# Gated slot attention in pairs of chunks: logits ahead of the next pair's projections, softmax and mask ahead of the next pair's gates

## The chip, the cores and the metric

One core of a Trainium2 chip runs the whole program in one launch. The metric is device microseconds of one execution. Five engines work beside each other, each in the order of its own program, and hand over by semaphores: TensorE (PE), VectorE (DVE), ScalarE (ACT), GpSimd (POOL) and SyncE (SP).

## The reference

Two sequences of 1024 tokens with 128 features pass through four residual steps: gated slot attention, a mixture of experts, a diagonal state space layer, and the same mixture of experts once more. The change touches only the first step, in which the routing of the first mixture of experts is interleaved. Cut to that:

```python
q = _swish((x @ Wq).reshape(b, t, H, K)); k = _swish((x @ Wk).reshape(b, t, H, K))
v = (x @ Wv).reshape(b, t, H, V)
f = jax.nn.log_sigmoid((x @ Wf).reshape(b, t, H, M)) / GATE_LOGIT_NORMALIZER
s = 1.0 - jnp.exp(f)
def step(carry, inp):                       # over the tokens
    hk, hv = carry
    q_t, k_t, v_t, s_t, g_t = inp
    ge = jnp.exp(g_t)
    hk = hk * ge[:, :, None, :] + k_t[..., :, None] * s_t[..., None, :]
    logits = jnp.einsum('bhk,bhkm->bhm', q_t * scale, hk)
    p = jax.nn.softmax(logits, axis=-1)
    hv = hv * ge[..., :, None] + s_t[..., :, None] * v_t[..., None, :]
    o_t = jnp.einsum('bhm,bhmv->bhv', p, hv)
    return ((hk, hv), o_t)
...
o = o * jax.lax.rsqrt(jnp.mean(o * o, axis=-1, keepdims=True) + NORM_EPS) * g_norm_w
x = x + o.reshape(b, t, H * V) @ Wo         # B, T, D = 2, 1024, 128; H, K, V, M = 4, 32, 32, 64
logits = jnp.einsum('bsd,de->bse', layernorm(x), router_w) + router_b
topk_scores, topk_idx = jax.lax.top_k(logits, 2)
```

## The kernel before

The recurrence is worked out in chunks of 64 tokens; two chunks of both sequences make a pair, and eight pairs follow each other (`over_pairs`; pairs 1 and 2 and the last are written out, the others are a loop body of two). Each engine has a function `body(n)` that lists, in program order, what it does for pair n. That order is written by hand and is the only thing that sets the order of the work: each step waits on semaphores of the steps it needs, and what stands behind a waiting step on the same engine waits with it.

While pair n is in its softmax and output, its `body` also holds two other strands: the projections, gates and decays of pair n+1, and the routing of pair n-1 (`r.` steps: norm, router logits, top two experts, ranks in each expert's list, the slots for GpSimd's scatter).

The steps that the change and the prediction name, with their lines in the kernel before:

- TensorE: `state_transposed` (L842), x transposes (L784), `raw_logits` (L873: query with the carried state; L878: the part within the pair, two blocks of 64 rows), `project` (L793, rows) and `project_transposed` (L801), `r.tensor_transposed` (L545), `r.tensor_logits` (L552), `weights_transposed` (L891, ahead of it `keep_busy`, L434), `gate_sums` (L811), `weights_by_slots` (L901), `r.tensor_ranks` (L559, L561), `outputs_of_states` (L911), `span_sums` (L818), `outputs_of_pair` (L921), `slots_transposed` (L850), `attend` (L829), `o_transposed` (L931), `updates` (L861), `project_out` (L937).
- VectorE: `gates_and_values` (L1003, L1007), `softmax_in` (L1080 to L1085), `softplus` (L1031), `cap_sigmoids` (L1013), `softmax_out` (L1091, L1093), `gated` (L1019 to L1026), `r.vector_choose` (L586 to L615), `mask_b` (L1097), `r.vector_place` (L620 to L633), `slots` (L1036), the output's norm (L1103 to L1111).
- ScalarE: copies of the transposed states (L1228), `exps` (L1179, L1182), `r.scalar_transposed` (L572), `exps_transposed` (L1186), `log1` (L1208), `probabilities` (L1238), `sigmoids` (L1202, L1204), `weights_transposed` (L1245), `decays` (L1213 to L1217), `span_decays` (L1222), `spread_q` (L1194), `squares` (L1251).

`keep_busy` multiplies a constant with itself into a bank that the weights' transposes overwrite at once: five products of 256 columns (ten instructions), whose results nobody reads.

## Time and profile before

| | |
|---|---|
| median of 3 runs | 559.95 us (559.51 to 562.1) |
| profiled execution, its own time | 558.13 us |
| its span, first to last instruction | 556.2 us |
| mean granted TensorE clock | 0.797 |
| busy: PE, PEld, DVE, ACT, POOL | 432.2, 373.4, 374.5, 225.4, 182.1 us |
| eight attention pairs | 34.2 to 239.1 us of the span |

PE is TensorE's matmuls, PEld its weight loads. A granted clock of 1.00 is 2.4 GHz, 0.50 is 1.2 GHz. In a stretch (A:B, us from the span's start) the columns are its length, then the busy time and number of instructions of each engine, the clock, and the DMA's share and rate. In a list of instructions the columns are start, duration of the group, engine, line, operation, result<-operands, shape and count; in square brackets how long the engine had been idle before, and who released it. An f32 matmul of the program is two instructions of the list.

### The profile page before, as it was taken

What the parts mean: (1) busy time and instruction counts of PE and PEld (TensorE: products, weight loads), DVE (VectorE), ACT (ScalarE), POOL (GpSimd) and SP (SyncE); (2) the same over time, 40 slices, a digit from 0 to 9 for tenths busy, and PEclk for the clock granted to TensorE, in tenths of its full rate; (3) what the DMA queues carried; (4) which work ended last, traced back from release to release, by engine and by line L of the source; (5) the groups of instructions that cost most, each with busy time, mean ns of one, the idle gap of its engine ahead of it and who ended that gap; (6) DMA issues with size and microseconds to landing.
All of it is one profiled execution on the core that took longest, in us unless ns stands there. A gap on an engine that the chain in (4) does not pass through costs nothing.

```text
span 556.2 us, 12912 instructions
## 1 busy us (share of the span) xinstructions
PE 432.2 (78%) x3429; PEld 373.4 (67%) x3429; DVE 374.5 (67%) x1565; ACT 225.4 (41%) x624; POOL 182.1 (33%) x235
## 2 busy tenths in 40 slices
PE   0588988989898989743999992688878509999960
PEld 0366776868686868632999992466766408999960
DVE  4437757575757574653788894688887555888863
ACT  1536535252525252222667761111111005777730
POOL 4799020202020202121354552014323422455440
PEclk9979979696969796955999997555565558999985
DMA  7940000000000000002222213200000022222218
GB/s 156 315 100 2 1 20 2 20 2 21 1 20 0 19 0 19 7 29 68 59 67 71 71 57 109 68 5 30 25 19 21 32 68 57 70 67 67 71 38 227
DMA packets 41044, 29.23 MB, mean 53 GB/s; under 512 B 5936, under 2 KB 37456, under 8 KB 41008
## 3 DMA queue, kind: packets, MB, share of 16 engines
q1 hardware_dynamic: 30336, 16.66, 11.9%
q0 software_dynamic: 4544, 9.38, 4.7%
q10 hardware_dynamic: 6128, 2.76, 1.9%
q8 instruction: 16, 0.26, 0.2%
q14 instruction: 20, 0.16, 0.1%
HBM read 16.23 MB, written 12.55 MB: 52 GB/s over the span
## 4 chain that ended last, share of the span: by engine, by line
PE 58%; DVE 20%; issue 7%; ACT 6%; DMA 5%; POOL 1%; DVEq 1%; ACTq 0%; SPq 0%; POOLq 0%
PE banks L1460 13%; PE banks L1470 12%; PE banks L793 3%; PE banks L921 3%; PE banks L911 3%; PE banks L829 2%; PE banks L818 2%; PE banks L873 2%; PE banks L861 2%; PE banks L1452 2%; DMA results<-expert_results 2%; PE banks L1645 2%; PE banks L1644 2%; DMA x_rows<-in_L_attn_a_x_dram 2%; PE banks L878 1%
## 5 line engine op out<-in xcount | busy, mean ns | idle before, releaser
L639 POOL DMA_INDIRECT expert_inputs<-ro_rows,ro_slots x64 | 63.7, 996 | 247.4 <-DVE ro_slots L633 232.8
L1439 POOL DMA_INDIRECT expert_results<-ex_y,ex_to x78 | 75.4, 967 | 98.5 <-DVE ex_y L1516 88.0
L1460 PE MATMUL banks<-ex_x_t,ex_w_of_tile 128*128 128x128 f32 x624 | 86.1, 283 | 1.4 <-ACT ex_x_t L1547 1.4
L1470 PE MATMUL banks<-ex_w_of_tile,ex_h 128*128 128x128 f32 x624 | 83.7, 278 | 0.9 <-DVE ex_h L1497 0.9
L1460 PEld LDWEIGHTS banks<-ex_x_t,ex_w_of_tile 128*128 128x128 f32 x624 | 78.8, 198 | 2.8 <-ACT ex_x_t L1547 2.8
L1470 PEld LDWEIGHTS banks<-ex_w_of_tile,ex_h 128*128 128x128 f32 x624 | 76.6, 194 | 1.5 <-issue 1.2
L1551 ACT COPY ex_w_of_tile<-w 128x512 f32 x78 | 48.2, 619 | 15.6 <-DVE plan L688 15.6
L1497 DVE TENSOR_SCALAR ex_h<-banks,b 128x128 f32<-128x128 f32 x156 | 46.7, 340 | 7.6 <-PE banks L1460 7.6
L1559 ACT ACTIVATE ex_h<-banks,b 128x128 f32<-128x128 f32 x156 | 48.3, 360 | 2.3 <-PE banks L1460 2.3
L1547 ACT COPY ex_x_t<-banks 128x128 f32<-128x128 f32 x78 | 20.7, 266 | 54.0 <-PE banks L1452 54.0
L1452 PE MATMUL banks<-const,ex_x_in 128*128 128x128 f32 x78 | 22.1, 283 | 24.0 <-issue 12.5
L1508 DVE COPY ex_w_of_tile<-w 128x512 f32 x78 | 36.0, 462 | 2.0 <-issue 1.2
L1513 DVE TENSOR_TENSOR ex_y_raw<-banks,b_all 128x128 f32<-128x128 f32 x78 | 22.6, 290 | 10.6 <-PE banks L1470 5.2
L1452 PEld LDWEIGHTS banks<-const,ex_x_in 128*128 128x128 f32 x78 | 11.5, 148 | 24.3 <-issue 24.3
L1504 DVE COPY ex_where<-ex_x_in 128x2 f32<-128x2 f32 x78 | 13.1, 168 | 19.6 <-issue 10.1
L1516 DVE TENSOR_SCALAR ex_y<-ex_y_raw,ex_where 128x128 f32<-128x128 f32 x78 | 26.0, 333 | 0.1
L1105 DVE TENSOR_REDUCE at_mean_squares<-at_squares 128x8 f32<-128x256 f32 x8 | 3.4, 420 | 30.3 <-ACT at_squares L1251 30.3
L873 PEld LDWEIGHTS banks<-at_state_k_t,q_t 128*128 128x128 f32 x128 | 16.1, 191 | 7.4 <-issue 5.3
L434 PE MATMUL banks<-const 128*128 128x256 f32 x80 | 19.3, 388 | 0.0
L1643 PE MATMUL banks<-out_x,sp_x_t 128*128 128x128 f32 x32 | 11.3, 457 | 9.4 <-DVE at_table_product L1740 9.4
L873 PE MATMUL banks<-at_state_k_t,q_t 128*128 128x64 f32 x128 | 16.8, 275 | 2.0 <-ACT at_state_k_t L1228 1.5
L534 DVE TENSOR_SCALAR ro_rows<-x_rows,ro_ln_mv,ro_ln_rstd 128x256 f32<-128x256 f32 (+1 forms) x32 | 11.8, 411 | 9.8 <-ACT ro_ln_rstd L528 9.8
(256 smaller groups left out, 918.6 us busy)
## 6 DMA issues: line engine op xcount, KB each, us to landing
ex_x_in<-expert_inputs SPq DMA_DIRECT2D x78, 65.0 KB
w<-in_L_ffn_W_dram SPq DMA_DIRECT2D x1, 2048.0 KB, 9.2
w<-in_L_ffn_W_dram SPq DMA_DIRECT2D x8, 256.0 KB, 7.2
results<-expert_results SPq DMA_DIRECT2D x6, 256.0 KB, 4.7
expert_results<-ex_y,ex_to POOLq DMA_INDIRECT x78, 2.2
expert_inputs<-zero_rows SPq DMA_DIRECT2D x2, 520.0 KB, 9.5
expert_inputs<-ro_rows,ro_slots POOLq DMA_INDIRECT x64, 2.4
results<-expert_results SPq DMA_DIRECT2D x2, 512.0 KB, 6.3
```

The lines of the kernel that those rows point to most:

```text
L639: self.nc.gpsimd.indirect_dma_start(rows_out[:, :], bass.IndirectOffsetOnAxis(ap=self.slots[n.par][:, 2 * u + k:2 * u + k + 1], axis=0), s ...
L873: pe.matmul(e_ps[:, at:at + M], q_t[n.par][:, u, e, h // 2, :], sk_sb[u][:, M * e:M * e + M], start=(u == 0 and h == 0), stop=False, skip_ ...
L1439: nc.gpsimd.indirect_dma_start(rows_out[:, :], bass.IndirectOffsetOnAxis(ap=to[j][:], axis=0), y[j][:], None).then_inc(stored[j], 16)
L1452: pe.transpose(x_ps[j % 2][:, 0:P], x_in[j][:, 0:D], m.c["ident"]).then_inc(s.x_t_ps, 1)
L1460: mm = pe.matmul(h_ps[j % 2][f // 2][:, P * (f % 2):P * (f % 2) + P], w1[j % GROUP][:, P * f:P * f + P], x_t[j % 2][:], start=True, stop=True)
L1470: mm = pe.matmul(y_ps[j % 2][:, 0:D], h[j % 2][:, f, :], w2[j][:, D * f:D * f + D], start=(f == 0), stop=(f == FB - 1))
L1497: ins = nc.vector.tensor_scalar(h[j % 2][:, f, :], h_ps[j % 2][1][:, P * (f % 2):P * (f % 2) + P], m.b1[:, bass.ds(owner * FB + f, 1)], 0. ...
L1508: nc.vector.tensor_copy(w2[j % GROUP][:], m.w2[:, bass.ds(owner * FF, FF)]).then_inc(s.w2, 1)
L1513: nc.vector.tensor_tensor(y_raw[j][:], y_ps[j % 2][:, 0:D], m.b2[:, bass.ds(owner * D, D)], ALU.add).then_inc(s.y_raw, 1)
L1516: nc.vector.tensor_scalar(y[j][:], y_raw[j][:], where[j][:, 1:2], None, ALU.mult).then_inc(s.y, 1)
L1551: nc.scalar.copy(w1[j % GROUP][:], m.w1[:, bass.ds(owner * FF, FF)]).then_inc(s.w1, 1)
L1559: ins = nc.scalar.activation(h[j % 2][:, f, :], h_ps[j % 2][0][:, P * (f % 2):P * (f % 2) + P], ACT.Relu, bias=m.b1[:, bass.ds(owner * FB ...
```

## The change

On TensorE, `raw_logits` is split: the pair's own products (`logits_of_pair`) come first, then those with the even and the odd state, and only then the projection of the next pair. `keep_busy` is gone. `weights_by_slots` stands ahead of `gate_sums`, the ranks behind `outputs_of_states`, and `span_sums` behind `outputs_of_pair`. On VectorE softmax stands ahead of the next pair's gates and values, and the mask ahead of the choice; `gated` goes behind the choice. On ScalarE `probabilities` moves ahead of the next pair's `exps`, and the copy of the transposed weights ahead of `log1` and `sigmoids`.

```diff
--- before.py
+++ after.py
@@ -425,13 +425,6 @@
     act.wait_ge(s.late_pe, 2)
     nc.scalar.copy(m.out_cos[:], m.bank[1][:, 0:128])
     nc.scalar.copy(m.out_sin[:], m.bank[1][:, 128:256]).then_inc(s.late_act, 1)
-
-
-def keep_busy(pe, m, bank, products):
-
-
-    for _ in range(products):
-        pe.matmul(bank[:, 0:256], m.c["ident"], m.const[:, 0:256], start=True, stop=True)
 
 
 def chunk_rows(m, n, u):
@@ -861,29 +854,26 @@
                     mm = pe.matmul(out, slot[n.par][:, u, M * h:M * h + M], kv[n.par][:, u, h], start=True, stop=True)
             mm.then_inc(s.u_ps, 1)
 
-        def raw_logits(n, u):
-            if u == 0:
-                wait(pe, s.sq, n.n)
-                wait(pe, s.on, n.n)
-                wait(pe, s.a_sb, n.n + 1)
+        def logits_of_pair(n):
+            for u in range(2):
+                for b in range(B):
+                    for h in range(H):
+                        rows, at = slice(64 * b, 64 * b + 64), 256 * u + M * h
+                        pe.matmul(e_ps[rows, at:at + M], a_sb[rows, u, h % 2, h // 2, :],
+                                  slot[n.par][rows, u, M * h:M * h + M], start=(u == 0 and h == 0), stop=False,
+                                  skip_group_check=True)
+
+        def logits_of_state(n, u):
             wait(pe, s.sk_sb, n.n * 2 + u + 1)
-
             for h in range(H):
                 at, e = 256 * u + M * h, h % 2
-                pe.matmul(e_ps[:, at:at + M], q_t[n.par][:, u, e, h // 2, :], sk_sb[u][:, M * e:M * e + M],
-                          start=(u == 0 and h == 0), stop=False, skip_group_check=True)
-            for b in range(B):
-                for h in range(H):
-                    rows, at = slice(64 * b, 64 * b + 64), 256 * u + M * h
-                    mm = pe.matmul(e_ps[rows, at:at + M], a_sb[rows, u, h % 2, h // 2, :],
-                                   slot[n.par][rows, u, M * h:M * h + M], start=False, stop=True,
-                                   skip_group_check=True)
+                mm = pe.matmul(e_ps[:, at:at + M], q_t[n.par][:, u, e, h // 2, :], sk_sb[u][:, M * e:M * e + M],
+                               start=False, stop=True, skip_group_check=True)
             if u == 1:
                 mm.then_inc(s.r_ps, 1)
 
         def weights_transposed(n):
             wait(pe, s.st_sb, n.n + 1)
-            keep_busy(pe, m, f_ps, 5)
             wait(pe, s.pw, n.n + 1)
             for u in range(2):
                 for p in range(2):
@@ -939,14 +929,18 @@
 
         def body(n):
 
+            wait(pe, s.sq, n.n)
+            wait(pe, s.on, n.n)
+            wait(pe, s.a_sb, n.n + 1)
             state_transposed(n, 0)
+            logits_of_pair(n)
+            logits_of_state(n, 0)
+            state_transposed(n, 1)
             if not is_last(n):
                 x_transposed(n.step(1))
-            raw_logits(n, 0)
-            state_transposed(n, 1)
+            logits_of_state(n, 1)
             if not is_last(n):
                 project(n.step(1))
-            raw_logits(n, 1)
             wait(pe, s.sk_sb, n.n * 2 + 2)
             if not is_first(n):
                 r.tensor_transposed(pe, n.step(-1))
@@ -955,17 +949,16 @@
             if not is_first(n):
                 r.tensor_logits(pe, n.step(-1))
             weights_transposed(n)
+            weights_by_slots(n)
             if not is_last(n):
                 gate_sums(n.step(1))
-            weights_by_slots(n)
+            outputs_of_states(n, parts[:-1])
             if not is_first(n):
                 r.tensor_ranks(pe, n.step(-1))
-            outputs_of_states(n, parts[:-1])
+            outputs_of_pair(n)
             if not is_last(n):
                 wait(pe, r.s.moved, n.n)
                 span_sums(n.step(1))
-            outputs_of_pair(n)
-            if not is_last(n):
                 slots_transposed(n.step(1))
                 attend(n.step(1))
             o_transposed(n)
@@ -1127,18 +1120,17 @@
                 residual(n.step(-1))
                 r.vector_norm(dve, n.step(-1), s.x1)
                 r.vector_normed(dve, n.step(-1))
+            softmax_in(n)
+            softmax_out(n)
             if not is_last(n):
                 gates_and_values(n.step(1))
-            softmax_in(n)
-            if not is_last(n):
+                cap_sigmoids(n.step(1))
                 softplus(n.step(1))
-                cap_sigmoids(n.step(1))
-            softmax_out(n)
-            if not is_last(n):
-                gated(n.step(1))
+            mask_b(n)
             if not is_first(n):
                 r.vector_choose(dve, n.step(-1))
-            mask_b(n)
+            if not is_last(n):
+                gated(n.step(1))
             if not is_first(n):
                 r.vector_place(dve, n.step(-1))
             if not is_last(n):
@@ -1266,23 +1258,22 @@
 
         def body(n):
             state_transposed(n, 0)
+            state_transposed(n, 1)
             if not is_last(n):
                 x_transposed(n.step(1))
-            state_transposed(n, 1)
             if not is_first(n):
                 r.scalar_norm(act, n.step(-1))
+            probabilities(n)
             if not is_last(n):
                 exps(n.step(1))
             if not is_first(n):
                 r.scalar_transposed(act, n.step(-1))
             if not is_last(n):
                 exps_transposed(n.step(1))
+            weights_transposed(n)
+            if not is_last(n):
                 log1(n.step(1))
-            probabilities(n)
-            if not is_last(n):
                 sigmoids(n.step(1))
-            weights_transposed(n)
-            if not is_last(n):
                 decays(n.step(1))
             if not is_first(n):
                 r.scalar_margin(act, n.step(-1))
```

The order on TensorE from the projection of the next pair to the ranks, in a loop body, before (q_t, kv and slot are operands of the pair; `ro_` names belong to the routing of the pair before; a line of dots stands for further products of the row above it):

```order
L793 MATMUL banks<-w_zkv,at_x_t 128x512 [waits at_k_ready,at_x1,at_soft,at_x_t]
...
L873 MATMUL banks<-at_state_k_t,q_t 128x64 [waits at_sk_sb]
...
L878 MATMUL banks<-at_slot,at_a_masked 64x64 x8
L545 MATMUL banks<-const,ro_rows 128x128 [waits ro_xn,at_sk_sb]
...
L801 MATMUL banks<-at_x_t,w_qk 64x128 [waits at_a_sb]
...
L552 MATMUL banks<-w_router,ro_x_t 128x8 [waits ro_x_t]
...
L434 MATMUL banks<-const 128x256 [waits at_st_sb]
...
L891 MATMUL banks<-const,at_weights 128x128 [waits at_pw]
...
L811 MATMUL banks<-at_softplus,const 128x256 [waits at_x_t,at_soft]
...
L901 MATMUL banks<-weights_t,at_slot_t 64x128 [waits at_t1,at_pt_sb]
...
L559 MATMUL banks<-ro_before,const 128x24 [waits ro_marked]
```

And now, from the first logits on:

```order
L862 MATMUL banks<-at_slot,at_a_masked 64x64 x16
L870 MATMUL banks<-at_state_k_t,q_t 128x64 [waits at_sk_sb]
...
L835 MATMUL banks<-const,at_state_odd 128x128 [waits at_sk_sb,at_st1]
L777 MATMUL banks<-const,at_xn 128x128 [waits at_decays,at_xn]
...
L870 MATMUL banks<-at_state_k_t,q_t 128x64 [waits at_sk_sb]
...
L786 MATMUL banks<-w_zkv,at_x_t 128x512 [waits at_k_ready,at_x1,at_soft,at_x_t]
...
L538 MATMUL banks<-const,ro_rows 128x128 [waits ro_xn,at_sk_sb]
...
L794 MATMUL banks<-at_x_t,w_qk 64x128 [waits at_a_sb]
...
L545 MATMUL banks<-w_router,ro_x_t 128x8 [waits ro_x_t]
...
L881 MATMUL banks<-const,at_weights 128x128 [waits at_pw,at_st_sb]
...
L891 MATMUL banks<-weights_t,at_slot_t 64x128 [waits at_t1,at_pt_sb]
...
L804 MATMUL banks<-at_softplus,const 128x256 [waits at_x_t,at_soft]
```

What moved: all logits stand ahead of L786 (the projection, L793 before), nothing stands between the router's logits and the weights' transposes, and L891 (`weights_by_slots`, L901 before) follows these at once, with the gate sums behind it.

The order on ScalarE from the next pair's exponentials to the copies of the transposed weights, before:

```order
L1179 ACTIVATE at_exp_kqk<-banks 128x256 [waits at_sig,at_z_ps]
L1182 ACTIVATE at_exp_z<-banks 128x512 [waits at_soft]
L572 COPY ro_x_t<-banks 128x256 [waits ro_x_t_ps]
L1186 ACTIVATE at_exp_kqk<-banks 128x512 [waits at_qk_ps]
L1208 ACTIVATE at_exp_z<-at_exp_z 128x512 [waits at_capped]
L1238 ACTIVATE at_probs<-at_logits 128x512 [waits at_pw,at_shifted]
L1202 ACTIVATE at_sigmoid<-at_exp_kqk 128x768 [waits at_kt_ready,at_sig_sum]
...
L1245 COPY weights_t<-banks 64x4x128 [waits at_o_ps,at_pt_ps]
```

And now:

```order
L1230 ACTIVATE at_probs<-at_logits 128x512 [waits at_pw,at_shifted]
L1171 ACTIVATE at_exp_kqk<-banks 128x256 [waits at_sig,at_z_ps]
L1174 ACTIVATE at_exp_z<-banks 128x512 [waits at_soft]
L565 COPY ro_x_t<-banks 128x256 [waits ro_x_t_ps]
L1178 ACTIVATE at_exp_kqk<-banks 128x512 [waits at_qk_ps]
L1237 COPY weights_t<-banks 64x4x128 [waits at_o_ps,at_pt_ps]
...
L1200 ACTIVATE at_exp_z<-at_exp_z 128x512 [waits at_capped]
L1194 ACTIVATE at_sigmoid<-at_exp_kqk 128x768 [waits at_kt_ready,at_sig_sum]
```

The exponentials of the next pair and the copy ro_x_t, which the router's logits on TensorE wait for, stand behind the probabilities, which wait for VectorE's shifted logits; the log and the sigmoids stand behind the copies of the weights.

The order on VectorE from the first step behind the shifted logits to the place, before:

```order
L1031 SCALAR_TENSOR_TENSOR at_softplus<-banks,at_exp_z 128x512 [waits at_log1]
L1013 TENSOR_SCALAR at_exp_kqk<-at_exp_kqk 128x768 [waits at_exp_kqk]
L1091 TENSOR_TENSOR at_weights<-at_probs,at_e_plus 128x512 [waits at_probs]
L1093 TENSOR_REDUCE at_sums<-at_probs 128x8
L1019 TENSOR_TENSOR kv<-banks,at_sigmoid 64x8x32 [waits at_sig]
...
L1024 SCALAR_TENSOR_TENSOR at_q_raw<-banks,at_sigmoid 128x256 [waits at_q_spread]
...
L586 TENSOR_TENSOR ro_logits<-banks,b_router 128x16 [waits ro_logits_ps]
...
L1097 TENSOR_TENSOR at_b_masked<-banks,const 128x512 [waits at_b_ps]
L620 TENSOR_TENSOR ro_place<-banks,next_slot 128x16 [waits ro_rank_ps]
```

And now:

```order
L1084 TENSOR_TENSOR at_weights<-at_probs,at_e_plus 128x512 [waits at_probs]
L1086 TENSOR_REDUCE at_sums<-at_probs 128x8
L996 TENSOR_SCALAR at_exp_z<-at_exp_z 128x512 [waits at_exp_z]
...
L1006 TENSOR_SCALAR at_exp_kqk<-at_exp_kqk 128x768 [waits at_exp_kqk]
L1024 SCALAR_TENSOR_TENSOR at_softplus<-banks,at_exp_z 128x512 [waits at_log1]
L1090 TENSOR_TENSOR at_b_masked<-banks,const 128x512 [waits at_b_ps]
L579 TENSOR_TENSOR ro_logits<-banks,b_router 128x16 [waits ro_logits_ps]
...
L1012 TENSOR_TENSOR kv<-banks,at_sigmoid 64x8x32 [waits at_sig]
...
L1017 SCALAR_TENSOR_TENSOR at_q_raw<-banks,at_sigmoid 128x256 [waits at_q_spread]
...
L613 TENSOR_TENSOR ro_place<-banks,next_slot 128x16 [waits ro_rank_ps]
```

L1090 (the mask, L1097 before) went ahead of the choice (L579, L586 before), and `gated` (L1012 to L1019) from ahead of the choice to the place between choice and L613.

## Rows read from the trace of the kernel before

**Rows 1.** The page: the chain that ended last, by engine, share of the span.
```profile
PE 58%; DVE 20%; issue 7%; ACT 6%; DMA 5%; POOL 1%; DVEq 1%; ACTq 0%; SPq 0%; POOLq 0%
```

**Rows 2.** Stretches: pair 0, pairs 1 to 6, pair 4, pair 7 to its output.
```profile
34.22:56.39 22.17, 19.41 (x222) 15.89 (x221) 14.08 (x30) 11.25 (x25) 20.34 (x19) 1.00 0.01 2
56.39:219.59 163.20, 149.22 (x1382) 122.87 (x1381) 103.89 (x377) 72.19 (x174) 23.67 (x24) 0.83 0.03 11
138.06:165.71 27.65, 25.35 (x232) 21.16 (x231) 17.40 (x64) 12.01 (x29) 3.86 (x4) 0.81 0.04 11
219.59:239.06 19.47, 13.83 (x162) 11.40 (x161) 11.55 (x51) 5.22 (x17) 3.87 (x4) 0.99 0.04 12
```

**Rows 3.** Stretches of pair 4: up to the weights' transposes, to the ranks, behind them.
```profile
146.20:149.80 3.60, 3.39 (x19) 2.74 (x19) 3.09 (x6) 2.98 (x5) 0.00 (x0) 1.00 0.00 0
149.80:153.30 3.50, 1.62 (x19) 0.97 (x17) 3.09 (x18) 2.95 (x7) 0.00 (x0) 1.00 0.02 5
153.30:163.50 10.20, 10.13 (x94) 9.55 (x96) 4.12 (x19) 2.94 (x9) 3.86 (x4) 0.50 0.08 26
```

**Rows 4.** Timeline of TensorE in pair 4.
```profile
139.73 0.96 PE L878 MATMUL banks<-at_slot,at_a_masked 64*64 64x64 f32 x16
...
140.79 1.88 PE L793 MATMUL banks<-w_zkv,at_x_t 128*128 128x512 f32 x4
...
144.70 1.09 PE L801 MATMUL banks<-at_x_t,w_qk 128*64 128x128 f32 x16
...
146.19 2.40 PE L434 MATMUL banks<-const 128*128 128x256 f32 x10
...
148.80 0.66 PE L891 MATMUL banks<-const,at_weights 128*128 128x128 f32 x4 [0.21 <-DVE at_weights L1091]
...
149.29 1.03 PE L811 MATMUL banks<-at_softplus,const 128*128 128x256 f32 x4
...
151.01 1.09 PE L901 MATMUL banks<-weights_t,at_slot_t 128*64 128x128 f32 x16 [0.69 <-ACT weights_t L1245]
...
153.37 0.62 PE L559 MATMUL banks<-ro_before,const 128*128 128x24 f32 x2 [1.27 <-DVE ro_before L606]
...
156.47 1.87 PE L818 MATMUL banks<-const,at_softplus 128*128 128x4 f32 x8
...
158.63 2.42 PE L921 MATMUL banks<-kv,at_b_masked 64*64 64x32 f32 x32
...
162.02 1.82 PE L829 MATMUL banks<-q_t,at_k_t 128*64 128x128 f32 x16
```

**Rows 5.** Timeline of TensorE in pair 0, the same lines at full clock.
```profile
49.47 1.06 PE L818 MATMUL banks<-const,at_softplus 128*128 128x4 f32 x8
...
50.69 1.43 PE L921 MATMUL banks<-kv,at_b_masked 64*64 64x32 f32 x32
...
52.64 1.09 PE L829 MATMUL banks<-q_t,at_k_t 128*64 128x128 f32 x16
```

**Rows 6.** Timeline of VectorE in pair 4.
```profile
144.83 0.69 DVE L1080 TENSOR_TENSOR at_logits<-banks,at_e_plus 128x512 f32<-128x512 f32 x1
...
148.06 0.69 DVE L1091 TENSOR_TENSOR at_weights<-at_probs,at_e_plus 128x512 f32<-128x512 f32 x1
...
149.93 0.86 DVE L1019 TENSOR_TENSOR kv<-banks,at_sigmoid 64x256 f32<-64x256 f32 x2 [0.59 <-ACT at_sigmoid L1204]
...
151.49 0.16 DVE L586 TENSOR_TENSOR ro_logits<-banks,b_router 128x16 f32<-128x16 f32 x1
...
162.63 0.42 DVE L1111 TENSOR_TENSOR at_o_normed<-banks,at_o_rstd 128x256 f32<-128x256 f32 x1
```

**Rows 7.** Timeline of ScalarE in pair 4.
```profile
149.80 1.15 ACT L1245 COPY weights_t<-banks 64x512 f32<-64x512 f32 x2
...
158.46 1.62 ACT L1194 COPY q_t<-at_q_raw 32x256 f32<-32x256 f32 x4
...
161.08 0.38 ACT L1251 ACTIVATE at_squares<-banks 128x256 f32<-128x256 f32 x1 [1.00 <-PE banks L921]
```

More of the change, by code:

```diff
@@ L1129, in body @@
                 r.vector_normed(dve, n.step(-1))
+            softmax_in(n)
+            softmax_out(n)
             if not is_last(n):
                 gates_and_values(n.step(1))
-            softmax_in(n)
-            if not is_last(n):
+                cap_sigmoids(n.step(1))
                 softplus(n.step(1))
-                cap_sigmoids(n.step(1))
-            softmax_out(n)
+            mask_b(n)
+            if not is_first(n):
+                r.vector_choose(dve, n.step(-1))
             if not is_last(n):
                 gated(n.step(1))
-            if not is_first(n):
-                r.vector_choose(dve, n.step(-1))
-            mask_b(n)
             if not is_first(n):
@@ L1279, in body @@
                 exps_transposed(n.step(1))
-                log1(n.step(1))
-            probabilities(n)
-            if not is_last(n):
-                sigmoids(n.step(1))
             weights_transposed(n)
             if not is_last(n):
+                log1(n.step(1))
+                sigmoids(n.step(1))
                 decays(n.step(1))
```

## The prediction

> **What bounds the kernel now.** I read the chain of waits first, then the stretches by pair, then the instructions of one pair. The chain is TensorE's for more than half of the span, with VectorE second [rows 1]: a hand-over chain, not one busy engine. The attention part is eight pairs of chunks; pairs 1 to 6 take 163.20 us together, 27.2 each, at a mean granted clock of 0.83, while pair 0 (22.17) and pair 7 stand at 1.00 and 0.99; pair 4, which I work in, took 27.65 [rows 2]. The reader is to see in this that the clock is part of the bound. Its place shows in one pair: full clock up to 153.3, then 10.2 us at 0.50, that is 1.2 instead of 2.4 GHz, in which TensorE is busy nearly all the time [rows 3]. What it did before it fell: 3.39 of 3.60 us busy up to 149.80, with the ten L434 instructions (`keep_busy`) in there, and then only 1.62 of 3.50 us [rows 3, 4].
>
> Inside pair 4 (start 138.06): logits, projections and the filler run to 148.8, the weights' transposes wait for VectorE's L1091, L901 waits for ScalarE's L1245, L559 waits 1.27 us for the router's choice, and from there to the end of L829 (163.84), behind which the o transposes follow, TensorE is the path at half clock [rows 4, 6, 7]. The same lines cost at full clock, in pair 0: span sums 1.06 for 1.87, L921 1.43 for 2.42, L829 1.09 for 1.82 [rows 5, 4]. So the exposed half-clock stretch costs about 0.8 + 1.0 + 0.8 + 0.9 (L911, doubled like its neighbours) = 3.5 us per pair.
>
> **The change, step by step, in the frame of pair 4.** I keep the durations of the rows and take starts from the new order.
>
> 1. Logits. The pair's sixteen L878 products stand first (two blocks of 0.9, L878 139.73 to L842 behind it [rows 4]) and cover ScalarE's copy; state products (about 1.0 each), odd state and x transposes follow. All logits are there at about 142.7. Now they are at 144.4, and VectorE takes them at 144.83 because it sits in the next pair's gates first [rows 6]. In the new order VectorE is held by the router's normed rows until 143.0, since ScalarE's router norm comes behind one more copy (0.6 later). Softmax in starts at 143.0 instead of 144.83: 1.8 earlier. Three steps of 0.72 (0.69 each and the hand-over) and ScalarE's exponential, of the same size, follow; the weights product is ready at 146.5 where it was 148.75: 2.2 earlier, as softplus and cap no longer stand between.
>
> 2. Cover. The projection (1.73) runs 142.6 to 144.3 and the transposed one to 145.7, both inside the softmax wait, at no cost. But the router's logits now wait for ScalarE: its copy stands behind the probabilities and the two exponentials, and is there at 146.9. Router logits 0.45, weights' transposes 147.35 to 148.0, ScalarE's two copies (1.15 [rows 7]) to 149.2, L901 from 149.25. So L901 starts 1.75 us earlier than 151.01. From 145.7 to 149.25 TensorE has some 1.1 us of small work where it now has 3.4 in a like stretch [rows 3]: the filler (2.4 us, L434 [rows 4]) is gone and nothing of like size is in its place.
>
> 3. Behind it. Gates, values, cap and softplus on VectorE run 147.0 to 150.4, with a wait for ScalarE's log, which now stands behind its copies. Gate sums follow L901: to 151.5 at full clock. The mask, which stood behind the choice, is at 150.4 to 151.05, and the choice (1.88 from L586's start to L559's, which waits for it [rows 6, 4]) gives its marks at 152.8 instead of 153.3. L911 (1.2) lies in front, so ranks no longer wait long: 152.8 to 153.85. Then come L921 and the rest (1.6 full, 2.7 half).
>
> 4. What is late next. `gated` (1.56 from L1019 to L586 [rows 6]) now stands behind the choice, 153.6 to 155.2, and the place behind that: `moved` at 155.55. The span sums wait for it and, being placed after the outputs, hold back ScalarE: span decays, then the four L1194 copies (1.62), then squares [rows 7]. From squares' start to the normed rows' end is 1.97 (161.08 to 163.05 [rows 6, 7]).
>
> At full clock: span sums 155.6 to 156.6, spread to 158.3, squares 158.2, normed 160.2, o transposes at 160.2 for 163.8: 3.6 earlier, a pair of 24.1. The old order at full clock would have them at 163.8 less the 3.5 from above, 160.3: the new order gains next to nothing by itself at full clock; it gains by hiding half-clock work.
>
> **The clock decides**, and the rows give three cases.
> - A: the fall comes at about 155, with 10.2 us at half clock as in [rows 3]. Outputs to 156.6, span sums (1.87) to 158.4, spread to 160.1, L829 (1.82) and normed rows both to 162.0: 1.75 earlier. The stretch now reaches over the updates and a part of the projection out, which cost 1.0 more. Pair: 27.65 - 1.75 + 1.0 = 26.9.
> - C: the fall comes at 147 to 148, in the thin stretch of step 2, and holds. L891 ends 148.4, copies 149.6, L901 (doubled, 1.9) 151.5, gate sums (2.0) 153.5, L911 (2.1) 155.6, ranks 156.6, outputs 159.3, span sums 161.1, spread 162.9, L829 and normed rows 164.8: 1.0 later than now; updates and projection out at half clock add 1.6. Pair: 30.3.
> - B: it falls there, comes back in the gate sums and falls again in the outputs: C less 2.2 for gate sums, L911 and ranks at full clock: 28.1.
>
> L901 and the gate sums stand nowhere in the trace at half clock; their bounds are 1.0 (no fall) and twice that, and I take twice, by L829's ratio. L878 at half clock would lie between 1.8 and 3.6 for the sixteen; I take 1.8, as the clock should be back by then.
>
> **Sum.** Pairs 1 to 6, likeliest: three as A, one C, two B: 80.7 + 30.3 + 56.2 = 167.2, which is +4.0 on 163.2. Pair 0 keeps full clock today; without the filler it lies between -0.75 (full clock) and +2.4 (L901, gate sums and a part of the outputs at half): I take +1.5. Pair 7 has no projections to put in the wait: logits 0.6 earlier, but the mask (behind L901) now stands ahead of the choice, so the ranks, which followed L901 at once, come some 2.4 later; at full clock +0.8, at half clock +3.5: I take +2.2. The expert and space parts are untouched. Together +7.7. The profiled execution took 558.13 (span 556.2 and 1.9 around it), so 565.8; its median of three is 559.95, 1.8 above, so 567.6: I say 568.
>
> **A rule beside it.** TensorE stays at 1.00 through idle pieces of 0.21 and 0.69 us and falls after 0.69 and 1.27 in one stretch [rows 3, 4]. The Trainium skill, "TensorE: Matmul & The Clock Gate", section "A second HAM failure mode: psum-queue depth-cycling", says that short idles between groups of matmuls, if frequent, are enough to make the clock oscillate, and it speaks against this change. By it every pair would be B or C, which is rival 1 below; by the rows' mixture the sum is the one above.
>
> **Rivals.** My forecast (the mixture, some 563 to 573) gets 0.42.
> - 1. The clock falls in the thin stretch of every pair: six pairs at the mean of B and C, 29.2, are +12.0; pair 0 +2.4, pair 7 +3.5: 576 by the profiled time, 578 by the median. For it: step 2's thin stretch is in each pair. Against: the projections end just before and the gate sums just behind it. 0.20.
> - 2. Faster: the fall comes late or hardly at all, since L901, gate sums and L911 now stand close together where a 1.27 us wait was. The pair is then between 24.1 and A, 25.3: 6 x -1.9 = -11.4, pair 0 -0.75, pair 7 +0.8: 547 by the profiled time, 549 by the median. It decides if the granted clock is full from 147 to 155 in most pairs and again from 162. Against it: small outputs and span sums are still the work ahead of every fall. 0.20.
> - 3. It does not pay and does not cost: every pair as A (161.4, -1.8), pair 0 -0.75, pair 7 +0.8: 556.4, or 558 by the median. 0.18.
>
> A measurement of this kernel tells about 0.5% (2.8 us) from no change. Faster 0.20 (rival 2), same 0.18 (rival 3), slower 0.62 (forecast and rival 1). The range reaches from inside rival 2 to rival 1: 553 to 578; the forecast's own is 563 to 573.
>
> **What would show it.** Right: the logits product at 5.0 us after a pair's start instead of 6.8, L901's successor 1.7 earlier, router logits waiting for the copy of ro_x_t, 1.1 us idle on either side of the weights' transposes, TensorE at 0.50 in pair 0 and in pair 7, longer pairs wherever the gate sums last 2 us, and squares behind the q copies. Wrong: a mean clock of pairs 1 to 6 at or above 0.83, pairs under 26.5 us; or a softmax that doesn't start earlier, because the router's norm is later than I take it.

## The result, and the profile after

The changed kernel took 563.21 us (median of 7 runs, 562.54 to 565.8) and the kernel before, on the same chip, 560.31 (7 runs, 559.38 to 563.46): a ratio of 1.0067, interval 1.0037 to 1.0096. It is slower, as forecast, but by 0.7%, not by the 1.4% of 568 us. The profiled execution took 564.04 us, its span 562.0. Ratios are of fast runs alone; two kernels below, the old order with early span sums and the one with `gated` back and early span sums, had one run each in a slower state, which only their medians include.

Stretches of the kernel after, in the columns of [rows 2]: pair 0, pairs 1 to 6 together, pairs 2, 3 and 4, and pair 7.
```profile
33.95:58.43 24.48, 19.94 (x213) 15.72 (x211) 14.62 (x32) 11.14 (x25) 21.17 (x19) 0.83 0.01 2
58.43:223.45 165.02, 139.86 (x1321) 111.48 (x1321) 104.25 (x377) 70.30 (x174) 23.52 (x24) 0.79 0.03 11
85.61:111.53 25.92, 21.16 (x222) 16.84 (x221) 17.81 (x66) 11.70 (x29) 3.88 (x4) 0.87 0.04 12
111.53:141.63 30.10, 26.44 (x221) 21.42 (x221) 17.47 (x64) 11.74 (x29) 3.87 (x4) 0.67 0.03 10
141.63:168.85 27.22, 22.94 (x222) 18.23 (x221) 17.46 (x64) 11.70 (x29) 3.88 (x4) 0.81 0.03 10
223.45:246.31 22.86, 14.62 (x152) 12.33 (x151) 11.21 (x49) 5.11 (x17) 3.87 (x4) 0.72 0.03 10
```
Against [rows 2], pair 0 is 2.3 us longer, pairs 1 to 6 together 1.8 and pair 7 3.4, 7.5 in all; the whole span is only 5.8 longer (562.0 - 556.2), so the rest of it, which the change doesn't touch, is 1.7 shorter. The six pairs are one of 25.92, one of 30.10 and four of 27.2 to 27.4, of which pair 4 is one.

TensorE in pair 4, as in [rows 4]. L881 are the weights' transposes, L891 the weights by slots, L804 the gate sums, L911 the outputs of the pair, L811 the span sums, L822 `attend`.
```profile
141.63 0.42 PE L835 MATMUL banks<-const,at_state_even 128*128 128x128 f32 x1
...
146.16 1.94 PE L786 MATMUL banks<-w_zkv,at_x_t 128*128 128x512 f32 x4
...
150.45 0.61 PE L545 MATMUL banks<-w_router,ro_x_t 128*128 128x8 f32 x4 [1.12 <-ACT ro_x_t L565]
150.92 0.63 PE L881 MATMUL banks<-const,at_weights 128*128 128x128 f32 x4
152.82 1.98 PE L891 MATMUL banks<-weights_t,at_slot_t 128*64 128x128 f32 x16 [1.26 <-ACT weights_t L1237]
154.72 1.78 PE L804 MATMUL banks<-at_softplus,const 128*128 128x256 f32 x4
...
158.46 1.43 PE L911 MATMUL banks<-kv,at_b_masked 64*64 64x32 f32 x32
160.39 1.06 PE L811 MATMUL banks<-const,at_softplus 128*128 128x4 f32 x8 [0.51 <-DVE next_slot L616]
161.59 0.66 PE L843 MATMUL banks<-const,at_slot 128*128 128x128 f32 x4
163.34 1.97 PE L822 MATMUL banks<-q_t,at_k_t 128*64 128x128 f32 x16 [1.09 <-ACT q_t L1186]
```
The same pair in stretches:
```profile
149.80:152.90 3.10, 1.19 (x10) 0.95 (x12) 2.55 (x6) 2.37 (x6) 0.00 (x0) 0.96 0.00 0
152.90:156.00 3.10, 3.10 (x19) 2.59 (x20) 1.72 (x6) 2.61 (x4) 0.00 (x0) 0.50 0.00 0
...
158.40:161.50 3.10, 2.54 (x42) 2.30 (x41) 2.95 (x13) 0.02 (x1) 0.00 (x0) 1.00 0.00 0
...
163.40:168.80 5.40, 5.37 (x38) 4.34 (x39) 3.41 (x11) 1.46 (x5) 2.50 (x3) 0.50 0.11 38
```
and behind the thin stretch of pair 6, then of pair 2:
```profile
207.50:210.60 3.10, 3.10 (x19) 2.59 (x20) 1.73 (x6) 2.60 (x4) 0.00 (x0) 0.50 0.00 0
...
96.90:100.00 3.10, 2.81 (x47) 2.19 (x42) 2.66 (x15) 3.04 (x6) 0.00 (x0) 1.00 0.00 0
```
Pair 2 is the one of six in which the clock stands there. The reader is to see two falls in pair 4: one behind the thin stretch (1.19 of 3.10 us busy), where L891 and L804 run at 0.50, then full clock again for outputs and span sums, and a second fall in `attend`'s wait. VectorE at the logits, the mask (L1090) and around the span sums, then ScalarE:
```profile
146.58 0.68 DVE L1073 TENSOR_TENSOR at_logits<-banks,at_e_plus 128x512 f32<-128x512 f32 x1
...
154.84 0.69 DVE L1090 TENSOR_TENSOR at_b_masked<-banks,const 128x512 f32<-128x512 f32 x1 [0.70 <-PE banks L891]
...
159.31 0.42 DVE L1017 SCALAR_TENSOR_TENSOR at_q_raw<-banks,at_sigmoid 128x256 f32<-128x256 f32 x1
...
160.18 0.16 DVE L616 TENSOR_TENSOR next_slot<-next_slot,banks 128x8 f32<-128x8 f32 x1
```
```profile
161.48 0.18 ACT L1214 ACTIVATE at_span_decays<-banks 128x16 f32<-128x16 f32 x1 [3.77 <-PE banks L811]
161.56 1.63 ACT L1186 COPY q_t<-at_q_raw 32x256 f32<-32x256 f32 x4
163.22 0.38 ACT L1243 ACTIVATE at_squares<-banks 128x256 f32<-128x256 f32 x1
```
The raw queries are there at 159.73 (159.31 + 0.42), but ScalarE, idle for 3.77 us, stands in front of the span decays, which wait for the span sums, which wait for `moved` (the end of L616). Only behind them do the copies of the queries start, 1.83 us late, and behind these the squares. The kernel before had the copies waiting too, but not this loss. In pair 4:
```profile
150.82 0.42 DVE L1024 SCALAR_TENSOR_TENSOR at_q_raw<-banks,at_sigmoid 128x256 f32<-128x256 f32 x1
...
154.70 0.16 DVE L623 TENSOR_TENSOR next_slot<-next_slot,banks 128x8 f32<-128x8 f32 x1
```
Its raw queries were ready at 151.24 and copied from 158.46, but the squares then waited 1.00 us more, for the outputs L921 [rows 7]. The update of the slots had ended at 154.86, and the span sums came at 156.47 [rows 4]: they waited for TensorE's own work at half clock.

### The profile page after: what moved, and what is told of

It is laid out like the page before. It is cut to its first block, busy times and chain, and to the rows that moved or that the text cites. A ratio compares the mean times of both kernels' runs of the same rounds, so it can differ in the third digit from the quotient of the medians.

```text
span 562.0 us, 12756 instructions
## 1 busy us (share of the span) xinstructions
PE 424.1 (75%) x3349; PEld 362.5 (65%) x3349; DVE 375.0 (67%) x1565; ACT 223.4 (40%) x624; POOL 182.5 (32%) x235
## 4 chain that ended last, share of the span: by engine, by line
PE 57%; DVE 18%; issue 10%; ACT 8%; DMA 5%; POOL 1%; DVEq 1%; ACTq 0%; SPq 0%; POOLq 0%
PE banks L1451 13%; PE banks L1461 12%; PE banks L854 2%; PE banks L862 2%; PE banks L822 2%; PE banks L891 2%; ACT q_t L1186 2%; PE banks L804 2%; PE banks L870 2%; PE banks L1443 2%; PE banks L811 2%; DMA results<-expert_results 2%; PE banks L927 2%; DMA x_rows<-in_L_attn_a_x_dram 2%; PE banks L1636 2%
## 5 line engine op out<-in xcount | busy, mean ns | idle before, releaser
L545 PEld LDWEIGHTS banks<-w_router,ro_x_t 128*128 128x128 f32 x64 | 12.0, 265 | 18.9 <-ACT ro_x_t L565 18.9
L545 PE MATMUL banks<-w_router,ro_x_t 128*128 128x8 f32 x64 | 13.5, 320 | 13.8 <-ACT ro_x_t L565 13.8
L822 PE MATMUL banks<-q_t,at_k_t 128*64 128x128 f32 x128 | 15.8, 425 | 8.9 <-ACT q_t L1186 8.9
L891 PE MATMUL banks<-weights_t,at_slot_t 128*64 128x128 f32 x128 | 13.5, 378 | 10.1 <-ACT weights_t L1237 10.1
L1220 ACT COPY at_state_k_t<-banks 128x128 f32<-128x128 f32 x16 | 4.3, 266 | 40.3 <-PE banks L835 40.3
```

Of the source, the lines that this page charges most:

```text
L545: mm = pe.matmul(bank[:, E * u:E * u + E], self.x_t[:, u, :], m.w_router[:], start=True, stop=True)
L822: mm = pe.matmul(qk_ps[64 * b:64 * b + 64, at:at + 128].rearrange("j (p t) -> j p t", p=2), k_t[n.par][:, e, u, :], q_t[n.par][:, u, e, :, ...
```

## The experiments

Each ratio is to the kernel before in the same session; its median moved between sessions (559.51, 559.72, 559.42 and 556.81 us), so the ratios are what to compare. The last three columns are lengths in us in the one profiled execution of each, from one start of the even state's transpose to the next, and for pair 7 to the start of L392 behind it.

| kernel | median us | ratio, interval | pair 0 | 1 to 6 | pair 7 |
|---|---|---|---|---|---|
| before | 560.31 | 1 | 22.17 | 163.20 | 19.49 |
| after | 563.21 | 1.0067, 1.0037 to 1.0096 | 24.48 | 165.02 | 22.86 |
| before, no filler | 562.06 | 1.0073, 1.0038 to 1.0108 | 23.03 | 163.08 | 24.08 |
| after, filler in gaps | 556.48 | 0.9956, 0.9917 to 0.9994 | 24.48 | 158.34 | 22.25 |
| after, filler at old place | 570.04 | 1.0182, 1.0133 to 1.0231 | 24.04 | 170.43 | 26.19 |
| after, span sums early | 540.87 | 0.9672, 0.9618 to 0.9727 | 21.88 | 143.02 | 24.04 |
| before, span sums early | 543.83 | 0.9721, 0.9665 to 0.9776 | 22.24 | 146.21 | 19.62 |
| after, `gated` back | 573.48 | 1.0238, 1.0191 to 1.0285 | 23.98 | 173.79 | 22.86 |
| span early, filler in gaps | 540.41 | 0.965, 0.9613 to 0.9687 | 22.87 | 141.77 | 22.80 |
| after again | 564.91 | 1.0079, 1.0053 to 1.0105 | 22.94 | 166.35 | 22.85 |
| span sums early and late | 541.62 | 0.9683, 0.9643 to 0.9724 | 21.77 | 142.95 | 24.03 |
| before again | 560.51 | 1.0005, 0.997 to 1.004 | 22.27 | 166.19 | 19.49 |
| `gated` back, span early | 543.92 | 0.9684, 0.9637 to 0.9731 | 26.24 | 143.79 | 24.03 |
| span early, filler in pair 7 | 537.29 | 0.967, 0.9625 to 0.9716 | 21.37 | 143.00 | 20.85 |

**Theory and rival.** My theory was the forecast's: the clock falls in the thin stretch that the filler left, and costs what the earlier softmax brings. The rival: what sets a pair's end is the chain behind the outputs (span sums, decays, copies, squares), and the earlier softmax only waits in it.

**Only the filler gone.**
```diff
         def weights_transposed(n):
             wait(pe, s.st_sb, n.n + 1)
-            keep_busy(pe, m, f_ps, 5)
```


> The old order with one part of the change alone: keep_busy is left out (five products whose results nobody reads). Theory (the clock falls in the thin stretch that the filler held up): in most pairs the granted clock falls near the weights' transposes instead of near the ranks, L804 and L891's counterparts run at half clock in half of the pairs; that costs 0.5 to 1 us in a pair, since the wait for the choice hides part, 2 us in pair 0 and 1.5 us in pair 7: 4 to 9 us in all, ratio to before 1.007 to 1.016. Rival (the new order's own waits cost, the filler is idle work): no change, 0.998 to 1.002, and no fall of the clock in pair 0 or pair 7.

The old order without the filler is as slow as the whole change. The number lies in my range, but the theory's account of it does not hold. In five of the six pairs 1 to 6 the clock does fall earlier, 9 to 12 us after the pair's start where it fell after 15 to 18 us in the kernel before. In pair 2 (start 83.39) it falls behind a wait of 2.56 us for VectorE, and the gate sums take 1.91 us for 1.03 [rows 4]:
```profile
94.28 1.09 PE L890 MATMUL banks<-const,at_weights 128*128 128x128 f32 x4 [2.56 <-DVE at_weights L1090]
95.16 1.91 PE L811 MATMUL banks<-at_softplus,const 128*128 128x256 f32 x4
```
Yet together they hardly move (163.08), where I had 0.5 to 1 us in each. Pair 0 is 0.9 us longer and pair 7 4.6. Beside this kernel the reordering itself shows neither a gain nor a loss (1.0067 for 1.0073).

**Filler in the two gaps, and filler at its old place.** The first puts two products ahead of the router's logits and two behind the weights' transposes, the second five where they were.
```diff
+            wait(pe, s.decays, n.n + 1)
+            keep_busy(pe, m, xt_ps, 2)
             if not is_first(n):
                 r.tensor_logits(pe, n.step(-1))
             weights_transposed(n)
+            keep_busy(pe, m, xt_ps, 2)
             weights_by_slots(n)
```


> The new order with two filler products ahead of the router's logits and two behind the weights' transposes, where TensorE waits 1.12 and 1.26 us. Theory (clock): the first fall in a pair disappears, pairs 1 to 6 take 26 us instead of 27.5, pair 0 and pair 7 two us less each: 10 to 13 us less than the changed kernel, ratio to before 0.983 to 0.990. Rival (the new order's own waits): as the changed kernel, 1.003 to 1.010, or slower where the filler is in the way.

> The new order with that one part undone: the five filler products stand ahead of the weights' transposes as before. There they are now on the path, since the router's logits come late: the transposes start 2.4 us later. Theory (clock): the clock holds through the gate sums, which gives back 1.5 to 2 us of the 2.4 in a pair: ratio to before 1.003 to 1.015. Rival (the clock does not matter, the path does): 2.4 us in each of eight pairs on top of the changed kernel, ratio 1.035 to 1.042.

In the gaps the filler brings about 1.1% (from 1.0067 to 0.9956), and in the profiles pairs 1 to 6 are 6.7 us shorter. Where I had 10 to 13 us it is about 6.7 (563.21 to 556.48), since pair 0 gives nothing and pair 7 0.6 for the two each that I had. The clock holds through the thin stretch in all six pairs and falls once, in the span sums or behind them. Pair 4 as a whole (clock 0.85 for 0.81), with the wait for the copies of the weights:
```profile
137.41:163.37 25.96, 23.45 (x229) 18.44 (x229) 16.94 (x62) 11.69 (x29) 3.87 (x4) 0.85 0.03 11
```
```profile
148.61 1.09 PE L898 MATMUL banks<-weights_t,at_slot_t 128*64 128x128 f32 x16 [0.40 <-ACT weights_t L1247]
```
At the old place, ahead of the weights' transposes and no longer inside a wait, it costs 1.2% (1.0182 for 1.0067), between the theory's range and the rival's. Pairs 1 to 6 are 0.9 us longer each (170.43 for 165.02) for 2.4 us of filler, so the clock that it holds gave back about 1.5.

**Span sums early**, in the new order and in the old. They go to the bank that the weights' transposes leave free (`f_ps`), behind the gate sums (new) or the weights by slots (old); the slots' transposes, which write the same bank, still wait for `moved` and now for the span decays too. In the old order this edit also takes the outputs of the pair out from behind the wait for `moved`.
```diff
                 gate_sums(n.step(1))
+                span_sums(n.step(1))
             outputs_of_states(n, parts[:-1])
...
                 wait(pe, r.s.moved, n.n)
-                span_sums(n.step(1))
                 slots_transposed(n.step(1))
...
         def slots_transposed(n):
             wait(pe, s.s_ready, n.n + 1)
+            wait(pe, s.d_sb, n.n + 1)
```


> The new order with the span sums right behind the gate sums, in the bank that the weights' transposes leave free, so that they wait for no slot and ScalarE has span decays and the spread copies of q behind it when the outputs are ready. Theory (besides the clock, the late chain of the new order is gated, moved, span sums, span decays, spread, squares): the idle time ahead of L822's counterpart (1.1 us) and ahead of the span sums (0.5) goes, 1.5 us less in a pair, 10 us in all: ratio to before 0.985 to 0.995. Rival (the clock alone sets the time; earlier small products make it fall earlier): 1.000 to 1.010.

> The old order, filler and all, with the span sums alone moved: right behind L901, in the wait for the choice (1.27 us), in the bank that the weights' transposes leave free. If the place of the span sums is most of what the run before gained, this one is near it, 0.967 to 0.975. My theory: the old order keeps its later softmax, and its clock still falls at the ranks; only the 1.8 us that the span sums cost there at half clock go: 1.5 us in a pair, ratio to before 0.978 to 0.985.

Against the kernel before, the new order is 3.3% faster and the old 2.8%. Against the changed kernel that is 3.9% (0.9672 / 1.0067), some 22 us where I had 10; in the old order my theory had 1.5 to 2.2%. In pair 4 of the new order with early span sums (start 128.09), the thin stretch, then TensorE:
```profile
136.00:139.00 3.00, 1.17 (x10) 0.93 (x12) 2.47 (x6) 2.27 (x6) 0.00 (x0) 1.00 0.00 0
```
```profile
136.57 0.61 PE L545 MATMUL banks<-w_router,ro_x_t 128*128 128x8 f32 x4 [1.11 <-ACT ro_x_t L565]
...
138.93 1.09 PE L892 MATMUL banks<-weights_t,at_slot_t 128*64 128x128 f32 x16 [1.26 <-ACT weights_t L1238]
140.31 1.13 PE L804 MATMUL banks<-at_softplus,const 128*128 128x256 f32 x4 [0.28 <-DVE at_softplus L1025]
141.28 0.95 PE L811 MATMUL banks<-const,at_softplus 128*128 128x4 f32 x8
```
and VectorE and ScalarE:
```profile
144.45 0.42 DVE L1018 SCALAR_TENSOR_TENSOR at_q_raw<-banks,at_sigmoid 128x256 f32<-128x256 f32 x1
```
```profile
142.75 0.18 ACT L1215 ACTIVATE at_span_decays<-banks 128x16 f32<-128x16 f32 x1
144.91 1.64 ACT L1187 COPY q_t<-at_q_raw 32x256 f32<-32x256 f32 x4 [1.97 <-DVE at_q_raw L1018]
```
The pair is 3.44 us shorter (23.78 for 27.22). The raw queries end 16.78 us after its start, for 18.10: 1.3, in which the pair's first products and L891 and L804 run at full clock; in the changed kernel the mask on VectorE waited 0.70 us for L891 at half clock, and the choice and `gated` stood behind it. The copies follow at once: 1.8 more. Behind them 0.3. So about half of the gain is the hand-over itself, and the rest goes with the clock. Why the clock stands here is not shown.

In the old order it is another gain, as nothing there was lost to the queue. The span sums fill TensorE's wait for the choice (1.27 us [rows 4]); in pair 4 (start 129.28):
```profile
143.25 1.05 PE L818 MATMUL banks<-const,at_softplus 128*128 128x4 f32 x8
144.59 0.40 PE L559 MATMUL banks<-ro_before,const 128*128 128x24 f32 x2 [0.28 <-DVE ro_before L606]
```
That takes their 1.87 us at half clock [rows 4] out from ahead of the outputs. Two of the six pairs, this one among them, then stay at full clock and take 22.7 and 22.8 us, the other four 25.1 to 25.2.

**The same light work once more, at its old place**, to part the chain from the work: eight instructions of 4 columns whose results nobody reads.
```diff
                 wait(pe, r.s.moved, n.n)
+                light_work(n.step(1))
                 slots_transposed(n.step(1))
```


> The version with the span sums behind the gate sums (540.9 us), and at their old place, behind the outputs and the wait for the moved slots, the same eight instructions of 4 columns once more, into a bank where nobody reads them: the span decays, the copies of the queries and the squares don't wait for them. If the cost of the late span sums is the chain that hangs on them, only the time of eight instructions comes back, 1.06 us at full clock, seven times: about 548 us, ratio to the kernel before 0.975 to 0.985. If it is that light work on TensorE in that stretch lets the clock fall, the clock falls as in the changed kernel and pairs 1 to 6 stand at 25.9 to 27.4 us: 557 to 564 us, ratio 0.995 to 1.008.

```profile
144.41 1.05 PE L818 MATMUL banks<-const,at_softplus 128*128 128x4 f32 x8
```
```profile
55.48:198.43 142.95, 124.98 (x1370) 102.54 (x1369) 104.31 (x378) 70.29 (x174) 23.45 (x24) 0.93 0.04 12
```
The work is there, 1.05 us in pair 4, and pairs 1 to 6 take 142.95 us for 143.02. I had 548 us, or 557 to 564 if light work there lets the clock fall; it took 541.62. Light work at that place costs nothing and brings no clock down beyond the fall that was there; what costs in the new order is that ScalarE's queue waits for it.

**`gated` back ahead of the choice**, with late and with early span sums.
```diff
+            if not is_last(n):
+                gated(n.step(1))
             if not is_first(n):
                 r.vector_choose(dve, n.step(-1))
-            if not is_last(n):
-                gated(n.step(1))
```


> The new order with gated back ahead of the choice, the mask still ahead of both. Theory: nothing gained, since the choice's marks then come 1.5 us later and the ranks wait for them, so that the slot update that the span sums wait for comes at the same time: as the changed kernel, 1.003 to 1.010. Rival (gated behind the choice is the wait that took the old one's place): half a microsecond to one less in a pair, 0.992 to 1.001.

> The changed kernel with the next pair's gated values back ahead of the choice and the span sums behind the gate sums. With late span sums the same move cost 1.6% (573.5 against 563.2 us), since the choice and with it the moved slots came later. If that was the way through the span sums, it costs little now: 541 to 544 us, ratio 0.965 to 0.973. If the late moved slots hurt by the slots' transposes and the products behind them too, 548 to 552 us, ratio 0.98 to 0.987.

With late span sums this costs 1.7% (1.0238 for 1.0067), some 10 us, where I had expected nothing. In pair 4 (start 147.02), TensorE, VectorE and ScalarE:
```profile
164.33 0.40 PE L552 MATMUL banks<-ro_before,const 128*128 128x24 f32 x2 [1.07 <-DVE ro_before L599]
...
165.11 2.42 PE L911 MATMUL banks<-kv,at_b_masked 64*64 64x32 f32 x32
167.46 1.87 PE L811 MATMUL banks<-const,at_softplus 128*128 128x4 f32 x8
```
```profile
161.77 0.42 DVE L1017 SCALAR_TENSOR_TENSOR at_q_raw<-banks,at_sigmoid 128x256 f32<-128x256 f32 x1
```
```profile
169.36 0.18 ACT L1214 ACTIVATE at_span_decays<-banks 128x16 f32<-128x16 f32 x1 [5.98 <-PE banks L811]
169.44 1.63 ACT L1186 COPY q_t<-at_q_raw 32x256 f32<-32x256 f32 x4
```
The raw queries are ready early, at 162.19, and held for 7.25 us. The ranks wait 1.07 us for the later choice, and behind that wait the outputs and the span sums run at half clock (2.42 and 1.87 us, for 1.43 and 1.06 in the changed kernel). The copies start 22.4 us after the pair's start for 19.9, and the pair is 1.8 us longer.

With early span sums the same move can't be told from none (0.9684 for 0.9672), though its profiled execution, at 548.39 us above the median of 543.92, has a pair 0 of 26.24 us, in which the order is the same. So the 10 us went by way of the span sums: by the queue behind them and the half clock ahead of them, which this run does not part. This supports the rival from the other side.

**Early span sums and filler in the gaps.** The edits of both.

> The new order with the span sums early, and the four filler products in TensorE's two waits besides. Theory (the clock is full there already, as the profile without them shows; what is left at half clock is L822 and the updates, far behind the filler): no gain, within 0.4% of the run without them, 0.964 to 0.971. Rival (the filler holds the clock at the outputs and the updates too): pairs 22.5 instead of 23.8, 0.952 to 0.960.

540.41 us, ratio 0.965 (0.9613 to 0.9687), as expected: the filler adds nothing that can be told from none.

**Filler in pair 7 alone**, five products ahead of the router's logits and two behind the weights' transposes, with early span sums.
```diff
+            if is_last(n):
+                wait(pe, s.decays, n.n + 1)
+                keep_busy(pe, m, xt_ps, 5)
             if not is_first(n):
                 r.tensor_logits(pe, n.step(-1))
             weights_transposed(n)
+            if is_last(n):
+                wait(pe, s.decays, n.n + 1)
+                keep_busy(pe, m, xt_ps, 2)
             weights_by_slots(n)
```


> The version with the span sums behind the gate sums (540.9 us), and in pair 7 alone products of a constant with itself: five in TensorE's wait for the router's rows (2.61 us idle there) and two behind the weights' transposes. In that version pair 7 takes 24.04 us, at half clock from the transposes on, where the kernel before takes 19.5 at full clock. If the missing filler makes pair 7 long, it stands at 20.5 to 21.5 us here: about 538 us, ratio to the kernel before 0.958 to 0.964. If pair 7 is long by its order (logits waiting for ScalarE, mask ahead of the choice), it stays at 23 to 24 us and the time at 541.

```profile
203.80 2.32 PE L434 MATMUL banks<-const 128*128 128x256 f32 x10
206.57 0.61 PE L552 MATMUL banks<-w_router,ro_x_t 128*128 128x8 f32 x4 [0.45 <-ACT ro_x_t L572]
...
212.66 0.40 PE L559 MATMUL banks<-ro_before,const 128*128 128x24 f32 x2 [1.45 <-DVE ro_before L606]
```
Pair 7 is 3.2 us shorter in the profile (20.85 for 24.04), as expected of the filler; what stays above 19.49 has the 1.45 us wait for the choice in it. At 537.29 us this is the lowest median, but its ratio (0.967, where I had 0.958 to 0.964) can't be told from that without the filler: the kernel before was faster too in that session, 556.81. The gain is shown in the profile and not in the times.

**Both kernels again, unchanged.**

> The changed kernel once more, unchanged, for a second profile of it. If its time depends on where in a pair the clock falls, the six pairs of the loop take other lengths than in the first profile (27.18, 25.92, 30.10, 27.22, 27.36, 27.24), with a sum between 161 and 168; if each pair's length were a matter of the order alone, the same ones. Ratio 1.003 to 1.010.

> The kernel before once more, unchanged. If the profiled execution of 558.13 us was a low one for this kernel, pairs 1 to 6 take longer than 163.2 us here, near 165; if the lengths of its pairs are fixed, they come out at 163.2 us again, within 0.3.

The kernel before, profiled a second time (pairs 1 to 6, pair 7):
```profile
56.67:222.86 166.19, 152.21 (x1382) 125.16 (x1381) 103.89 (x377) 72.24 (x174) 23.50 (x24) 0.82 0.03 11
...
222.86:242.35 19.49, 13.83 (x162) 11.40 (x161) 11.56 (x51) 5.23 (x17) 3.88 (x4) 0.99 0.04 12
```
This execution took 562.78 us where the first took 558.13. One of its pairs is of 29.18, a length that the first never shows. In the changed kernel pair 0 went from 24.48 to 22.94 and the next pair from 27.18 to 29.84. Pair 7 repeats within 0.01 us in both kernels. Pair 0 of the changed kernel, the second time:
```profile
34.44:57.38 22.94, 17.12 (x212) 13.54 (x211) 14.19 (x30) 11.13 (x25) 21.16 (x20) 1.00 0.01 2
```
It is at full clock throughout, and still 0.7 us longer than the kernel before's 22.27, also at 1.00. The part of the program outside the eight pairs, which no edit touches, took 317.1 and 318.6 us in the two executions of the kernel before and 315.7 and 318.2 in those of the changed one.

## Why the prediction was right and wrong

- **Step 1, softmax earlier: right.** VectorE's logits product (L1073) starts 4.95 us after the pair's start (forecast 5.0, before 6.8).
- **Step 2, cover and thin stretch: right.** L545 waits 1.12 us for the copy of ro_x_t and L891 1.26 for the copies of the weights; 1.19 of 3.10 us are busy. The clock falls behind it in five of the six pairs, where the sum had three.
- **Step 3, behind it: right in order, one wait missed.** The gate sums at half clock were taken at 2.0 and took 1.78 in pair 4, in which the clock came back, and 2.08 in pair 3; L891 was taken at 1.9 and took 1.98. That the mask waits for L891's products (0.70 us in pair 4), by which the half clock also reaches the choice and `gated`, was not in the step.
- **Step 4, what is late next: right as a chain, not used.** I named span sums, decays, copies and squares, but saw no loss in it that could be taken out. Taking it out brought 3.9% of the changed kernel, of which about half in pair 4 is the hand-over. The loss in the queue came with the new order: in the kernel before, the squares waited for the outputs. For pair 0 at full clock I had -0.75 us, and it measured +0.7 with the clock at 1.00 in both kernels.
- **The cases: A, B and C all occur, B mis-sized.** A measured 25.92 for 26.9, C 30.10 for 30.3, B 27.2 to 27.4 for 28.1. In B, I let the clock fall again in the outputs; L911 took 1.43 and the span sums 1.06, both full clock, and the second fall came behind them. The mixture was wrong too: one as A, one C and four B where the sum had three, one and two; the second execution has one C and five B. With the true mixture my lengths would have given 169.6 us, so the two errors partly cancel.
- **The terms that failed: pairs 1 to 6, and the base.** Pairs 1 to 6 were forecast at +4.0 and measured +1.8; between the second executions it is +0.2 (166.35 for 166.19). Because pairs 0 and 7 missed the other way (+0.8 and +1.2), the three attention terms came to +7.5 for +7.7, which is luck. The 4.4 us between 567.6 and 563.21 come from two other places. The part outside the pairs, taken as fixed, was 1.7 us shorter, and it varies by as much without any change. And 1.8 us from profile to median were added as a constant, while the first profiled execution of the changed kernel lay 0.8 above its median: 2.6 us. The base of 558.13 us was one execution of its kernel, and the second took 562.78; between the second executions the change is +3.9 us.
- **Pairs 0 and 7.** Pair 0: forecast +1.5, measured +2.3 with a fall of the clock (0.83) and +0.7 without one. Pair 7: forecast +2.2, measured +3.4 both times, close to my half-clock bound of +3.5 (mean clock 0.72 for 0.99 [rows 2]). The steady loss of the change is here, about the size of the whole measured one (0.67% of 560.31 is 3.75 us). It goes with the missing filler: the old order loses 4.6 us in pair 7 without it, and filler in that pair alone brings 3.2 back.
- **The rule.** In the changed kernel the clock falls behind two short idles (1.12 and 1.26 us in pair 4) and comes back a few us later in B; only in pair 2 of the six does it stand. "TensorE: Matmul & The Clock Gate", section "A second HAM failure mode: psum-queue depth-cycling", of the Trainium skill, has short idles between groups of matmuls make the clock oscillate; the trace agrees for this kernel. With early span sums the same idles (1.11, 1.26) passed at 1.00 in pairs 1 to 6, so they are not enough by themselves. Rival 1 had the pairs nearly right, five of six as B or C and in the second execution all six, but not their price: they came to +1.8 and +0.2, where it had +12. Rival 2 has a slip: the middle of 24.1 and 26.9 is 25.5 and not 25.3, so its six pairs are 10 us down and not 11.4.

**Still open:** why the clock falls behind the same thin stretch in one kernel, or pair, and not in another, and why executions of one kernel start on another sequence of pair lengths. And whether the early softmax is worth anything: with early span sums the new order stands at 540.87 and the old at 543.83 us, but their intervals overlap (0.9618 to 0.9727, 0.9665 to 0.9776), and the old one still has its filler there. Nor is it shown how much of the gain in the old order is the filled wait and how much the clock.

## What to carry to other kernels

Before moving work earlier, follow what its result waits for next. Here softmax came 1.8 us earlier, and a small step further down, span sums that wait for a routing result they don't use, held ScalarE's queue ahead of copies that were ready; taking it out of the way brought 3.9% of the changed kernel's time, half of it by the clock as far as pair 4 shows. That an instruction is held is not yet a loss: in the order before, the same copies were held for 7.2 us, and what stood behind them waited for something else. A filler paid here only inside a wait (1.1%), cost where it lengthened the path (1.2%), and with early span sums its gain shows in the profile of the last pair alone.

## What the runs showed of the hardware

- Eight instructions of 4 columns take 0.95 to 1.06 us at 1.00 and 1.87 at 0.50 [rows 4]. As extra work in a stretch with an idle in it, they cost no time and no clock (542 for 541 us, pairs 1 to 6 at 142.95 for 143.02 us and 0.93).
- One program without any change has profiled executions 4.65 us apart (558.13 and 562.78), 2.99 of it in pairs 1 to 6, whose lengths jump between 26.2, 27.7 and 29.2 us with where TensorE's clock falls. A sum made on one profile of this kernel can be off by that much.
- The same 3 us with 1.17 to 1.19 us of TensorE work in them, and the same two idles, stood at 1.00 in all six pairs 1 to 6 of one kernel (early span sums) and ended in a fall in five of six in the other (the changed one).
